# Gating with two positions a token, keys ahead of queries and values, and the gate projection later, in a two-layer graph-and-mixture kernel

**Trace summary.** The page is one execution under the profiler, slowest core; times in us unless marked ns, Lnnn a source line. Parts: engine busy times, 40 slices in busy tenths (PEclk is TensorE's granted clock), DMA queues, the critical chain, the costliest instruction groups (busy, mean ns, idle before and its releaser), DMA issues.

```text
span 351.5 us, 5816 instructions
## 1 busy us (share of the span) xinstructions
PE 320.6 (91%) x2342; PEld 225.2 (64%) x2342; DVE 208.1 (59%) x543; ACT 117.8 (34%) x247; POOL 54.7 (16%) x75
## 2 busy tenths in 40 slices
PE   4499998899999999999999999998989759999995
PEld 3359596485858753577954544576675449989742
DVE  6646977387988774341403489942769994344251
ACT  5263265020201200132210254565476453531210
POOL 4600000100000000000000300074800794000000
PEclk9699999999999999999999989999987975899999
DMA  7997330204233111241000000000000000000001
GB/s 255 403 400 307 120 119 2 82 38 138 103 119 121 48 72 22 106 176 55 2 0 0 0 3 0 0 2 0 1 5 0 3 4 4 4 0 2 0 0 60
DMA packets 4156, 24.38 MB, mean 69 GB/s; under 512 B 857, under 2 KB 985, under 8 KB 1442
## 3 DMA queue, kind: packets, MB, share of 16 engines
q1 hardware_dynamic: 4130, 24.02, 18.3%
HBM read 23.50 MB, written 0.52 MB: 68 GB/s over the span
## 4 chain that ended last, share of the span: by engine, by line
PE 76%; DVE 16%; ACT 4%; issue 3%; DMA 1%; POOL 0%; SPq 0%; DVEq 0%; POOLq 0%; ACTq 0%
PE bank L422 16%; PE bank L506 8%; PE bank L436 6%; PE wide L422 5%; PE wide L436 4%; DVE bank L1508 3%; DVE T_n L1510 3%; PE bank L838 2%; PE wide L557 2%; PE bank L631 2%; PE bank L634 2%; PE bank L479 2%; PE bank L484 1%; PE wide L479 1%; ACT F_a L939 1%
## 5 line engine op out<-in xcount | busy, mean ns | idle before, releaser
L422 PE MATMUL bank<-ring,F_a 128*128 128x512 f32 x128 | 59.5, 614 | 0.7 <-ACT F_a L939 0.4
L422 PEld LDWEIGHTS bank<-ring,F_a 128*128 128x128 f32 x128 | 24.5, 198 | 28.3 <-issue 27.3
L506 PE MATMUL bank<-split 128*128 128x256 f32 x168 | 27.9, 314 | 9.8 <-ACT split L948 5.1
L506 PEld LDWEIGHTS bank<-split 128*128 128x128 f32 x168 | 23.5, 205 | 13.7 <-DVE split L1250 8.6
L307 POOL TENSOR_TENSOR rstd<-mv,mhalf 128x1 f32<-128x1 f32 x12 | 6.6, 549 | 132.5 <-DVE mv L1162 132.2
L939 ACT ACTIVATE F_a<-bank 128x512 f32<-128x512 f32 x8 | 4.8, 597 | 57.6 <-PE bank L400 57.6
L422 PE MATMUL wide<-ring,F_a 128*128 128x512 f32 x32 | 16.5, 663 | 1.4 <-ACT F_a L939 1.4
L948 ACT ACTIVATE split<-dst,ewl 128x256 fp32r<-128x256 bf16 x34 | 15.9, 501 | 1.0 <-DVE dst L1248 0.8
L506 PE MATMUL bank<-many 128*128 128x256 f32 x104 | 15.4, 296 | 0.0
L436 PE MATMUL bank<-F_b,ring 128*128 128x256 f32 x64 | 14.3, 382 | 0.0
L506 PEld LDWEIGHTS bank<-many 128*128 128x128 f32 x104 | 13.2, 191 | 1.7 <-issue 1.7
(11 more groups left out here) (357 smaller groups left out, 647.2 us busy)
## 6 DMA issues: line engine op xcount, KB each, us to landing
ring<-in_weights SPq DMA_DIRECT2D x20, 1024.0 KB, 4.9
rows<-in_rows SPq DMA_DIRECT2D x1, 1548.0 KB, 13.0
xs<-in_x SPq DMA_DIRECT2D x1, 512.0 KB, 3.7
out<-xs SPq DMA_DIRECT2D x2, 256.0 KB, 2.0
gw<-in_gw SPq DMA_DIRECT2D x1, 184.0 KB, 13.9
ws<-in_ws SPq DMA_DIRECT2D x1, 128.0 KB
edge_i<-in_edges SPq DMA_DIRECT2D x1, 34.0 KB, 1.7
ew<-in_edge_weights SPq DMA_DIRECT2D x1, 34.0 KB, 1.8
```

Of the source, the lines that this page charges most:

```text
L422: last = mm(b[:, :], act[:, k, c * P:(c + 1) * P], wslot(u)[:, k, :], start=(k == 0), stop=(k == FC - 1))
L506: last = mm(bank[b][:, c * N:(c + 1) * N], held[:, 0, c * P:(c + 1) * P], held[:, 1 + part, :], start=False, stop=False, skip_group_check= ...
```

**Timings so far.**

| | us |
|---|---|
| median of 3 runs (353.57 to 354.88) | 354.23 |
| profiled execution, its own time | 353.21 |
| its span in the trace | 351.5 |
| busy in the span: TensorE, VectorE, ScalarE, GpSimd | 320.6, 208.1, 117.8, 54.7 |
| substitution, L1508 and L1510, 31 each | 10.8 and 10.5 |
| one ScalarE copy of 128x512 out of PSUM (L939) | 0.60 |
| one GpSimd product of 128x512 with a broadcast (L354) | 1.17 |

**Reference program.**

```python
scores = softmax(h @ Wgate)
rw, sel = top_k(scores, TOPK)
rw = rw / sum(rw)
w_full = zeros(...).at[bi, li, sel].set(rw)
m = transpose(w_full > 0, (2, 0, 1))
q = _l2norm(_silu(h @ Wq).reshape(Bs, Ls, H, DK))
k = _l2norm(_silu(h @ Wk).reshape(Bs, Ls, H, DK))
v = _silu(h @ Wv).reshape(Bs, Ls, H, DV)
beta = sigmoid(h @ Wb)
g = -exp(A_log) * softplus(h @ Wa + dt_bias)
beta_e = beta[None] * m[..., None]
g_e = where(m[..., None], g[None], 0.0)
def step(S, x):
    qt, kt, vt, bt, gt = x
    S = S * exp(gt)[..., None, None]
    kv = einsum('bhk,ebhkv->ebhv', kt, S)
    delta = (vt[None] - kv) * bt[..., None]
    S = S + kt[None, :, :, :, None] * delta[..., None, :]
    ot = einsum('bhk,ebhkv->ebhv', qt * scale, S)
    return (S, ot)
...
core = einsum('ble,eblhv->blhv', w_full, o)
gate = _silu((h @ Wg).reshape(Bs, Ls, H, DV))
core = core * rsqrt(mean(core * core) + 1e-05) * o_norm_weight * gate
return core.reshape(Bs, Ls, VDIM) @ Wo
```

**Patch.**

- Ranks are taken from the logits instead of the softmax; a token has two positions (the sum and the maximum of its positions over the experts) instead of four, so `perm` is filled by four instructions instead of eight, and the gathered values have 20 columns (beta, decay, four weights) instead of 68.
- The keys are projected first and the first half of the values with the queries; the second half of the values comes between decay rows. Query gathers, value gathers, the transposed `perm` and the query products now stand behind the products that feed the substitution.
- The decay series, the inverse roots (a power of -1/2) and part of the zeroing run on GpSimd; ScalarE loads no square-root table.
- One half of the gate projection stands behind the diagonal blocks, the other behind the recurrence; the tail works on the two halves in turn. All three stretches of `keep_clock` in this block are gone.
- Of the eight products with the decay matrix, GpSimd makes four instead of six, VectorE four instead of two. Several PSUM banks are assigned otherwise.

GpSimd:

```diff
+            eab = dl[:, 2, 0, :].rearrange("p (o e) -> p o e", o=1).to_broadcast([P, NC, HEADS])
...
+            def series(k):
+                link(g.tensor_scalar(pl, pl, 1.0 / k, None, ALU.add))
+                link(g.tensor_tensor(pl, pl, s2, ALU.mult))
...
+            def inverse_root(ss, n):
+                g.wait_ge(S["squares"], n)
+                g.tensor_tensor(ss[:, :], ss[:, :], mhalf[:, :], ALU.pow).then_inc(S["roots"], 1)
...
+            g.wait_ge(S["aabs"], 2)
+            link(g.tensor_tensor(s2, s_a, s_a, ALU.mult))
+            link(g.tensor_scalar(pl, s2, 1.0 / 17, None, ALU.mult))
+            for k in (15, 13, 11):
+                series(k)
+            inverse_root(hmx, 1)
+            for k in (9, 7, 5, 3):
+                series(k)
+            link(g.tensor_scalar(pl, pl, 1.0, None, ALU.add))
+            link(g.tensor_tensor(pl, pl, s_a, ALU.mult))
+            link(g.tensor_scalar(pl, pl, 2.0, None, ALU.mult))
+            link(g.tensor_scalar(sp_, x_a, 0.0, None, ALU.max))
+            link(g.tensor_tensor(sp_, sp_, pl, ALU.add))
+            g.wait_ge(S["decay_exp"], 2)
+            link(g.tensor_tensor(sp_, sp_, eab, ALU.mult))
...
+            inverse_root(hsum, 2)
             g.wait_ge(S["pv"], 1)
             for h in range(HEADS):
-                g.tensor_tensor(zb[:, h, :, :], ident[:, :].rearrange("p (o t) -> p o t", o=1).to_broadcast([P, PC, P]),
+                g.tensor_tensor(MT[:, h, :].rearrange("p (c t) -> p c t", c=PC), ident[:, :].rearrange("p (o t) -> p o t", o=1).to_broadcast([P, PC, P]),
                                 pv[:, :, h:h + 1].to_broadcast([P, PC, P]), ALU.mult).then_inc(S["zb"], 1)
-            g.wait_ge(S["kp_ps"], 2 * FC)
-            g.memset(T_a[:, :], 0.0).then_inc(S["zeroed"], 1)
             for h in range(POOLED):
                 g.wait_ge(S["scan"], h + 1)
                 g.wait_ge(S["kkb"], h + 1)
                 g.tensor_tensor(at_head(h), MT[:, h, :].rearrange("p (c t) -> p c t", c=PC),
                                 kkb[h % 2].rearrange("p (c t) -> p c t", c=PC), ALU.mult).then_inc(S["at_pool"], 1)
```

TensorE:

```diff
-                proj_chunk(fm(F_a), U_DQ, bank[4 - c], "dq_ps", c)
+                proj_chunk(fm(F_a), U_DK, bank[4 - c], "dk_ps", c)
...
-            proj_tm(fm(F_a), U_DK, bank[5], bank[6], "dk_ps")
-            proj_tm(fm(F_a), U_DV, bank[7], bank[0], "dv_ps")
+            proj_tm(fm(F_a), U_DQ, bank[5], bank[6], "dq_ps")
+            proj_chunk(fm(F_a), U_DV, bank[7], "dv_ps", 0)
...
             pe.wait_ge(S["perm"], 1)
-            pe.wait_ge(S["silu"], 2)
+            pe.wait_ge(S["vals"], 3)
             for p in range(PC):
                 for c in range(NC):
-                    last = mm(bank[3][:, p * 68:(p + 1) * 68], permf[:, c, p * P:(p + 1) * P],
-                              vals[:, c, :, :], start=(c == 0), stop=(c == NC - 1))
+                    last = mm(bank[0][:, p * 20:(p + 1) * 20], permf[:, c, p * P:(p + 1) * P],
+                              vals[:, c, :], start=(c == 0), stop=(c == NC - 1))
             last.then_inc(S["vals_ps"], 1)
-            keep_clock(1, 16)
-            for n in range(2 * FC):
...
+            def gathered(n):
...
                 for c in range(NC):
                     for part in range(2):
                         last = mm(bank[KP_BANKS[n]][:, :], tm2(split[:, at + part, :])[:, c, k * P:(k + 1) * P],
                                   perm[:, c, :], start=(c == 0 and part == 0), stop=(c == NC - 1 and part == 1))
                 last.then_inc(S["kp_ps"], 1)
...
-            pe.wait_ge(S["hi"], 3)
-            pe.wait_ge(S["lo"], 3)
-            for p in range(PC):
-                pe.wait_ge(S["kp"], p + 2)
-                for c in range(NC):
-                    for part in range(2):
-                        last = mm(bank[VP_BANKS[p]][:, :], perm[:, c, p * P:(p + 1) * P],
-                                  tm2(split[:, 2 + part, :])[:, c, :],
-                                  start=(c == 0 and part == 0), stop=(c == NC - 1 and part == 1))
-                last.then_inc(S["vp_ps"], 1)
-            for p in range(PC):
-                if p % 2 == 0:
-                    pe.wait_ge(S["kp"], 6 + p // 2)
-                for c in range(NC):
-                    last = tp(bank[(7, 0)[p // 2]][:, (p % 2) * N + c * P:(p % 2) * N + (c + 1) * P],
-                              permf[:, c, p * P:(p + 1) * P], ident[:, :])
-                if p % 2:
-                    last.then_inc(S["vp_ps"], 1)
-            pe.wait_ge(S["vp"], PC)
-            pe.wait_ge(S["kp"], 8)
-            pe.wait_ge(S["vp"], PC + 2)
-            keep_clock(1, 10)
-            pe.wait_ge(S["pv"], 1)
...
+            def value_half(ks):
+                for k in ks:
+                    last = mm(bank[0][:, :], fm(F_a)[:, k, P:2 * P], wslot(U_DV)[:, k, :], start=(k == 0),
+                              stop=(k == FC - 1))
+                return last
+            pe.wait_ge(S["hi"], 1)
+            pe.wait_ge(S["lo"], 1)
+            pe.wait_ge(S["silu"], 3)
+            gathered(0)
+            gathered(1)
+            gathered(2)
+            pe.wait_ge(S["a0"], 1)
+            for c in range(PC):
+                last = tp(bank[2][0:HEADS, c * P:(c + 1) * P], a4[:, c, :], ident[:, :])
+            last.then_inc(S["aT_ps"], 1)
+            pe.wait_ge(S["silu"], 5)
+            decay_row(0)
+            decay_row(1)
+            gathered(3)
+            decay_row(2)
+            pe.wait_ge(S["kp"], 2)
+            pair_products(0, 0, KK_BANKS, "kk_ps")
+            decay_row(3)
+            pe.wait_ge(S["kp"], 4)
+            pair_products(1, 0, KK_BANKS, "kk_ps")
+            decay_row(4)
+            pe.wait_ge(S["kkb"], 2)
+            pair_products(2, 0, KK_BANKS, "kk_ps")
+            decay_row(5)
+            pe.wait_ge(S["kkb"], 4)
+            pair_products(3, 0, KK_BANKS, "kk_ps")
+            decay_row(6)
+            value_half((0, 1))
+            decay_row(7)
+            value_half((2, 3)).then_inc(S["dv_ps"], 1)
             pe.wait_ge(S["at_pool"], POOLED)
             pe.wait_ge(S["at_dve"], HEADS - POOLED)
             for t in range(B):
@@ -763,22 +786,59 @@
                     last = mm(bank[4 + t // 16][r, (t % 16) * B:(t % 16 + 1) * B], AT[r, :, q * B + t], ident[r, r],
                               start=True, stop=True)
             last.then_inc(S["ab_ps"], 1)
...
-            pe.wait_ge(S["at_dve"], HEADS - POOLED)
-            proj_chunk(fm(F_a), U_DG, bank[7], "dg_ps", 0)
-            pe.wait_ge(S["kd"], 2)
+            pe.wait_ge(S["hi"], 2)
+            pe.wait_ge(S["lo"], 2)
+            for n in range(FC, 2 * FC):
+                gathered(n)
...
+            pe.wait_ge(S["cT"], 1)
+            pe.wait_ge(S["kp"], 6)
             pair_products(0, 1, QK_BANKS, "qk_ps")
-            pe.wait_ge(S["kd"], 3)
-            proj_chunk(fm(F_a), U_DG, bank[6], "dg_ps", 1)
+            pe.wait_ge(S["kp"], 8)
+            pair_products(1, 1, QK_BANKS, "qk_ps")
+            pe.wait_ge(S["qk"], 1)
+            pair_products(2, 1, QK_BANKS, "qk_ps")
+            pe.wait_ge(S["qk"], 3)
+            pair_products(3, 1, QK_BANKS, "qk_ps")
+            for j in range(PAIR_HEADS):
+                pe.wait_ge(S["qk"], 5)
+                if j >= 2:
+                    pe.wait_ge(S["crow"], j - 1)
+                crow_product(j)
+            pe.wait_ge(S["qk"], 7)
+            for c in range(PC):
+                if c >= 2:
+                    pe.wait_ge(S["kd"], c - 1)
+                keys_tm(c)
+            pe.wait_ge(S["hi"], 3)
+            pe.wait_ge(S["lo_v"], 1)
+            for p in range(PC):
+                pe.wait_ge(S["crow"], PAIR_HEADS if p else PAIR_HEADS - 1)
+                if p >= 2:
+                    pe.wait_ge(S["vp"], p - 1)
+                for c in range(NC):
+                    for part in range(2):
+                        last = mm(bank[VP_BANKS[p]][:, :], perm[:, c, p * P:(p + 1) * P],
+                                  tm2(split[:, 2 + part, :])[:, c, :],
+                                  start=(c == 0 and part == 0), stop=(c == NC - 1 and part == 1))
+                last.then_inc(S["vp_ps"], 1)
+            pe.wait_ge(S["kd"], PC - 1)
+            for p in range(PC):
+                if p == 2:
+                    pe.wait_ge(S["vp"], PC - 1)
+                for c in range(NC):
+                    last = tp(bank[PT_BANKS[p // 2]][:, (p % 2) * N + c * P:(p % 2) * N + (c + 1) * P],
+                              permf[:, c, p * P:(p + 1) * P], ident[:, :])
+                if p % 2:
+                    last.then_inc(S["vp_ps"], 1)
...
             pe.wait_ge(S["kd"], PC)
-            for j in range(1, PAIR_HEADS):
-                pe.wait_ge(S["qk"], 2 * j - 1)
-                pair_products(j, 1, QK_BANKS, "qk_ps")
-            pe.wait_ge(S["crow"], PAIR_HEADS)
             pe.wait_ge(S["qk"], HEADS)
...
                     last.then_inc(S["xd_ps"], 1)
```

(169 more changed lines are left out.)

260 lines of the change are left out of this document (81 added, 179 removed).

**Forecast.** TensorE's single queue ahead of the substitution was taken to bound its start, with the dependent VectorE run of about 25 us kept. From 354.2 us, 19 leave ahead, 5 return behind, 3 leave at the tail: 337 us, range 330 to 346.

**Outcome.** Faster: a run takes 3.2% less time than it did.

The kernel after takes 342.71 us (341.7 to 343.7) against 353.99 us of the kernel before (four runs here, three in the table above); the ratio is 0.968, interval 0.964 to 0.972. That is 11.3 us less. The profiled span fell from 351.5 to 340.4 us. All times here are medians of executions in the faster of two states that the chip shows; one execution of one experiment, of 350.27 us, fell in the slower one and is not counted.

What follows compares the result with a forecast made beforehand.

Steps and rivals of the forecast that it cites:

- The substitution starts 19 us earlier: Ahead of the substitution: TensorE's queue loses clock keeping, query and value gathers; start near 244 us instead of 263.1.
- with 5.8 us of clock keeping 13.4: TensorE ahead of the substitution: about 8 us of gathers plus 3.45 and 2.32 us of clock keeping leave the path.
- The 6 us given to transposes, ranks, positions and half a value projection: Ahead of the substitution: moved transposes, ranking logits directly, two positions and later half value projection save an estimated 6 us.
- About 5 us come back behind the substitution: Between substitution and L801: ScalarE's copies end about with it, TensorE still has transposes and a gate chunk; 5 us lost.
- The reason given: Beside the substitution: ScalarE copies 22 tiles plus scaled keys, near 20 us; TensorE then has transposes and a gate chunk.
- 3.7 us of gate projection ahead of the next products: Behind the substitution: one gate chunk, 3.70 us for eight matmuls, stands on TensorE ahead of L801.
- The tail saves 3 us: At the tail: 4.33 us of clock keeping gives way to a 3.7 us gate chunk, halves overlap; about 3 us saved.
- The gate multiplication left out of the recurrence: In the recurrence: one gate multiplication fewer, counted within the about 3 us saved with the tail.
- The way to the other side, about 358 us: Rival: TensorE's clock drops through gathers and tail, GpSimd's decay series delays the first gather; gain eaten; slower: chance 0.07.

**Why the prediction was right in direction and range, and where its terms were off.**

The main cause of the 11.3 us is that the query gathers, the value gathers and the transposes of the permutation left TensorE's queue ahead of the substitution and run beside it. The stretch in which they had stood, from the first key gather to the first scan, fell from 17.7 to 6.7 us: 11.0 us. With that work alone put back in front of the substitution, its first step came at 262.2 us instead of 247.3 us and the kernel took 356.35 us against 342.71 us. Some 5 of these 13.6 us are a wait that this placing adds (TensorE stood 5.37 us until VectorE had the remaining part of the queries); the other 8.6, an estimate, are still most of the gain.

The forecast was 354.2 - 19 + 5 - 3 = 337 us, within 330 to 346 us; 342.71 us were measured. The forecast lies 5.7 us too low; the three terms missed by 3.2, 0.9 and 2.0 us. In turn:

**The substitution starts 19 us earlier (forecast): 15.8 us measured.** The place of the gain was right; the size was too large, and one of its terms was wrong.

- The term that failed: "with 5.8 us of clock keeping 13.4". It took two entries of the chain of waits, 3.45 and 2.32 us of zero products, as time that would leave. With both stretches left out of the kernel before, and nothing else changed, it took 354.08 us: ratio 1.002 (0.999 to 1.005). The first had ended just as the remaining part of the keys was ready; without it the granted clock behind fell to 0.64 and the sixteen matmuls of the first gathers took 5.50 instead of 3.89 us, which took up the second. The forecast had counted 5.8 us for it, and yet only 3.2 of the 19 us are missing: what else moved was worth more than it was priced at, which was luck.
- The 6 us given to transposes, ranks, positions and half a value projection were not measured apart. The trace shows the first key gather 5.7 us earlier, in spite of a new wait of 4.0 us: TensorE stands idle until GpSimd's decay values are there at 219.15 us. GpSimd's run has two inverse roots of 128x16 by a power, 3.17 and 2.94 us, which the prediction did not price; before, a ScalarE square root and a VectorE reciprocal took 0.21 and 0.25 us (and each change of ScalarE's table 1.28 us).
- Behind the idle stretch the key gathers ran at a granted clock of 0.50, 5.3 us for twelve matmuls. Filling it with zero products brought the gathers to the upper level and the first scan 2.8 us forward, and yet the kernel took 345.93 us: TensorE then idled 2.72 us at GpSimd's next products, and the granted clock of the 6 us behind was 0.72 instead of 1.00. Taking two of GpSimd's eight diagonal products away shortened its run by 2.0 us and gave 342.0 us, no change; adding three took 345.39 us. So two ways of almost equal length lead to the last key products (GpSimd's diagonal products ended at 232.03 us, the copy of the first key products, which GpSimd's next product needs as well, at 231.88 us), and neither alone is the cause of the shortfall; what both together cost is not measured.
- The last wait ahead of the first step was VectorE's own: the remaining part of the queries took 2.94 us instead of the 1.22 us it had before, while GpSimd worked on an operand of the same size (2.37 us from 242.69 us), and a scan of 1.35 us followed. TensorE's diagonal products had ended at 245.2 us; the first step came at 247.35 us.

**About 5 us come back behind the substitution: 5.9 us measured.** The reason given held in the main: the chain of the kernel after runs from 246.3 us through the query gathers, query products, the products for the crossing decays, ScalarE's scaled keys and the value gathers, and no longer through the substitution. ScalarE's last copy of the permutation ended at 272.25 us and the substitution at 272.81 us, as forecast. The query gathers took 6.21 us at a granted clock of 0.60; four gathers in a row before, the last of the keys and three of the queries, took 3.79 us. The prediction did not foresee that. The other half of the reason, 3.7 us of gate projection ahead of the next products, is not borne out as a price: with three quarters of that chunk left out the kernel took 342.54 us, and waits without a releaser in the profile took its place. They end 2.4 to 2.5 us behind a packet of the instruction queue, and five such packets span 14.15 us with the whole chunk and without most of it. So the traces point to the supply of instructions as the limit there; no run shows it.

**The tail saves 3 us: 1.0 us measured.** From the end of the last product of the recurrence to the end of the span it took 17.4 us before and 16.4 us after. The gate chunk took 3.6 us, the 4.33 us of zero products went, and the halves overlap. But each half waits for a GpSimd power of 128x8, 1.64 and 2.15 us, where one ScalarE root of 0.22 us had served both. From the timeline of the kernel after:

```profile
325.16 1.64 POOL L418 TENSOR_TENSOR hsum<-hsum,mhalf 128x8 f32<-128x8 f32 x1 [49.37 <-DVE hsum L1618]
...
326.90 0.69 DVE L1627 TENSOR_TENSOR T_a<-T_a,hsum 128x512 f32<-128x512 f32 x1 [1.09 <-POOL hsum L418]
...
330.73 0.69 DVE L1627 TENSOR_TENSOR T_a<-T_a,hsum 128x512 f32<-128x512 f32 x1 [0.88 <-POOL hsum L418]
```

VectorE waits 1.09 and 0.88 us for them. The gate multiplication left out of the recurrence saved nothing: from the first solve to the last product of the recurrence it took 31.4 us before and 31.3 us after.

**The way to the other side, about 358 us.** Both of its parts were there, the lower clock in the gathers (0.50) and GpSimd ahead of the first gather (a wait of 4.0 us), but the time stayed 15 us below that.

**What to carry to other kernels.**

A stretch of filler in the chain of waits is worth nothing until it is seen what would end the wait in its place; here it hid a wait that ended at the same time, and it kept up the clock of what followed. Filler in one idle stretch can also open another one further on, where the clock falls instead. When work is moved beside a long dependent run, count the load of each engine beside that run before counting the gain, since the moved work may become the longer of the two. Where an engine is relieved and nothing happens, look for a second way of the same length: one run that lengthens and one that shortens the suspect tell a single cause from two equal ones. When work is put back to price a move, the order on every engine that it waits for has to be put back too, or the price holds a wait of the experiment's own.

**What the runs showed of the hardware that was not expected.**

- GpSimd's power costs by the element: 0.55 us for 128x1, 1.64 and 2.15 us for 128x8, 2.94 and 3.17 us for 128x16, while its products of 128x16 take 0.21 us.
- VectorE's subtraction of two 128x1024 operands took 1.22 us with GpSimd idle (kernel before) and 2.94 us beside a GpSimd subtraction of that size (2.37 us) that had started 0.52 us earlier. At another place of the kernel after GpSimd paid instead: its scalar add of 128x16 took 1.32 us beside such a subtraction of VectorE (1.23 us) that had started 0.02 us earlier, and 0.25 us elsewhere. In both pairs the later one paid. The Trainium skill, "GPSIMD Engine Reference", section "8. Key points", says that the two share their SBUF interfaces, with contention for VectorE instructions with two SBUF inputs. The trace agrees, with a factor of 2.4 for VectorE in the first pair.
- Zero products that keep the granted clock up were neutral in one place (ratio 1.002 without them) and a loss in another (345.93 against 342.71 us with them; the idle time moved to a later place, and the granted clock behind it was 0.72 instead of 1.00).
- In queues of many small products TensorE stood up to 2.16 us with no releaser in the profile. Of 21 such gaps in the eight traces, 19 ended 2.35 to 2.77 us behind a 16 KB packet of the DMA queue that the profile calls instruction.
